# A macaron block on one core: the sequence loops of both attentions written out

## The chip, the cores and the metric

One core of a Trainium2 chip runs the whole program. The metric is the device time of one execution in microseconds, from the kernel's own runs; the profile is of one further execution. PE is TensorE (PEld its weight loads), DVE is VectorE, ACT ScalarE, POOL GpSimd, and SP the engine that issues the DMAs.

## The reference

Input x is 8 sequences of 256 tokens of 512 numbers, in 32-bit floats. Two layers follow each other, each a half feed-forward, an attention and another half feed-forward:

```python
x = x + 0.5 * L0_ffn(layernorm(x))
x = x + L0_attn(layernorm(x))     # convolution, 16 heads of 64, blocks of 128 tokens
x = x + 0.5 * L0_ffn(layernorm(x))
x = x + 0.5 * L1_ffn(layernorm(x))
x = x + L1_attn(layernorm(x))     # 32 heads of 16; 256 tokens each, causal
x = x + 0.5 * L1_ffn(layernorm(x))
```

(The second attention takes its sequence length from x, so that it is 256.) A feed-forward is `silu(gate) * up`, with a hidden width of 1376; those of layer 1 have low-rank additions to their weights, which the kernel merges into the weights once.

## The kernel before, in words

The program is written engine by engine: each of the five engines has its own list of instructions, in the order in which the code emits it, and engines wait for each other by semaphores that count up. No scheduler moves anything. There are five stages: the first feed-forward, attention 0, a chain of two feed-forwards (layer 0's second, layer 1's first), attention 1, and the last feed-forward. Every 32-bit matrix product is three products of a high and a low part.

The feed-forwards run over four groups of 512 tokens. On PE, VectorE and ScalarE three of the four groups are a hardware loop (`Fori`; two groups where an attention has already opened the first): one copy of the code and a register that counts the passes. In the trace their branches are at L320 and L317 on PE.

The attentions run over the 8 sequences. Each is software-pipelined by a function `step`: one step of attention 0 (a unit `c` of four heads) or of attention 1 (a unit `u`, 8 per sequence) does pieces of several sequences at once, so that PE always has something to do: it turns the probabilities of one unit (L814 and L1376, transposes), takes the scores of a later one (L801, L1361), weighs the values of an earlier one (L829, L1392), and does a part of a projection (L727, L1338, L1347, L1409). The same `step` exists for PE, ScalarE, VectorE and GpSimd.

`attn0_loop` and `attn1_loop` set the order. `attn0_loop` writes out the first four bodies, runs bodies 2, 3 and 4 as a loop, and writes out the last three; a body begins at step 3 of one sequence and ends with step 2 of the next. `attn1_loop` writes out two bodies, loops three times over two bodies (an odd and an even sequence, since some buffers alternate), and writes out the last; a body begins at step 2 and ends with step 1 of the next sequence. Four engines run each of these loops, each with its own branch, which the trace puts on the loop's own line: L600 for attention 0 and L1234 for attention 1.

Inside a loop the sequence number is a register. So every wait whose count depends on it, such as `pe.wait_ge(s.mx, unit)` at L1357, and every address in x that depends on it, such as `X(i, t)` in `normalise` at L1571, is worked out in registers while the kernel runs. Where the sequence number is a Python number, the count and the address stand in the instruction.

In step 5 of attention 1 PE takes scores behind two waits, the first for the queries and keys of the unit, the second for the maxima of the unit before:

```python
        if e == 0:
            pe.wait_ge(s.qk_out, KD * i + t + 1)
        if at_least(unit, 1):
            pe.wait_ge(s.mx, unit)
```

Of the kernel before, what the change touches and what calls it, by code (L numbers as in the profile page):

```python
# [11 lines left out]
NSEQ, SEQ, D = 8, 256, 512  # L12
# [577 lines left out]
def attn0_loop(engine, step):  # L590

    def body(i):
        for c in range(TURN0, C_UNITS):
            step(i, c)
        for c in range(TURN0):
            step(i + 1, c)

    for i in range(-2, 2):
        body(i)
    with engine.Fori(2, NSEQ - 3) as i:  # L600
        body(i)
    for i in range(NSEQ - 3, NSEQ):
        body(i)
# [22 lines left out]
def attn0_pool(pool, s, M, C, X, f, passes, rstd):  # L626
# [34 lines left out]
    def step(i, c):  # L661
# [8 lines left out]
        if c == 0 and exists(i):  # L670
            pool.wait_ge(s.xn, QT * i + QT)
            for t in range(QT):
                pool.tensor_tensor(X(i, t), X(i, t), M.proj_b[:, :], ALU.add).then_inc(s.x_bias, 1)

    attn0_loop(pool, step)


# [36 lines left out]
def attn0_tensor(pe, s, M, C, ps, over, merge, transposes, gate_up):  # L714
# [196 lines left out]
    pe.wait_ge(s.w_split, W0_COLS // D)  # L911
    pe.wait_ge(s.zeros, 4)
    attn0_loop(pe, step)


# [8 lines left out]
def attn0_scalar(act, s, M, C, ps, factor, token_parts):  # L924
# [77 lines left out]
    act.wait_ge(s.b_in, 32)  # L1002
    act.wait_ge(s.zeros, 4)
    attn0_loop(act, step)


# [217 lines left out]
def attn1_loop(engine, step):  # L1224

    def body(i, odd):
        for u in range(TURN1, UNITS):
            step(i, odd, u)
        for u in range(TURN1):
            step(i + 1, 1 - odd, u)  # L1230

    body(-1, 1)
    body(0, 0)
    with engine.Fori(0, NSEQ // 2 - 1) as j:  # L1234
        body(2 * j + 1, 1)
        body(2 * j + 2, 0)
    body(NSEQ - 1, 1)
    for u in range(TURN1, TURN1 + QT):
        step(NSEQ, 0, u)
# [12 lines left out]
def attn1_pool(pool, s, M, C, X, f, passes, rstd):  # L1252
# [37 lines left out]
    def step(i, odd, u):  # L1290
# [8 lines left out]
        if u == 4 and exists(i + 1):  # L1299
            bias(i + 1)  # L1300

    attn1_loop(pool, step)


# [9 lines left out]
def attn1_tensor(pe, s, M, C, ps, transposes, gate_up):  # L1314
# [98 lines left out]
    def step(i, odd, u):  # L1413
# [36 lines left out]
        if isinstance(i, int) and i == NSEQ and u < 2:  # L1450
            gate_up(u)

    attn1_loop(pe, step)


# [8 lines left out]
def attn1_scalar(act, s, M, C, ps, token_parts):  # L1464
# [71 lines left out]
    act.wait_ge(s.b_in, 64)  # L1536
    act.wait_ge(s.zeros, 1)
    attn1_loop(act, step)


# [546 lines left out]
```

## Time and profile before

| what | value |
|---|---|
| median of 3 runs | 2295.53 us (2294.06 to 2298.5) |
| profiled execution | 2293.86 us, its span 2292.1 us |
| PE busy | 2230.5 us, 97% of the span |
| VectorE, GpSimd, ScalarE busy | 45%, 34%, 31% |
| clock granted to TensorE, mean | 0.994 of full |

The span is cut by the stages: the first feed-forward to about 381 us, attention 0 to about 763, the two chained feed-forwards to about 1499, attention 1 to about 1917, the last feed-forward to the end. A busy PE is not PE at its peak, since its matmuls overlap; how far it is held up is read from the idle time before its instructions and from how long equal pieces of work take. Branches, register operations and waits are work of an engine's sequencer: they appear with a q behind the engine's name, and are not counted as busy.

### The profile page before, as it was taken

Reading aid. Unit: us, or ns where it says so; the run is one execution under the profiler, and the core shown is the slowest. Engines: PE = TensorE matmul, PEld = TensorE weight load, DVE = VectorE, ACT = ScalarE, POOL = GpSimd, SP = SyncE. Lnnn points to the kernel's source line nnn. Section 1 sums busy time; section 2 is a strip of 40 time slices with the busy share of each in tenths; the row PEclk is TensorE's granted clock in tenths of the full one; section 3 lists DMA queues with packets and bytes.
Section 4 is the critical chain, followed back from the end, with each engine's and each line's share of the span. In section 5 each row is a group of like instructions: output and inputs, shape, how many; then the busy total and the mean of one; then the engine's idle time right before and its main releaser. Section 6 shows DMA issues by size and latency. Waiting matters only on the chain.

```text
span 2292.1 us, 35944 instructions
## 1 busy us (share of the span) xinstructions
PE 2230.5 (97%) x13891; PEld 1854.1 (81%) x13891; DVE 1021.8 (45%) x2542; ACT 721.7 (31%) x1560; POOL 769.6 (34%) x670
## 2 busy tenths in 40 slices
PE   8999999899999899999999999989999998999999
PEld 7888887788888788888888888878878776888887
DVE  3323244566566432323322222377777774232221
ACT  1112111345455211211111111156666663121111
POOL 6500042234444750003700002357666667600000
PEclk9999999899999999999999999999999999999999
DMA  5200012520000220001300000100000002200000
GB/s 173 67 0 0 0 55 75 177 74 29 1 0 1 83 66 1 0 0 45 98 12 0 0 0 28 46 1 2 2 2 2 2 2 69 71 19 19 0 19 19
DMA packets 40325, 72.22 MB, mean 32 GB/s; under 512 B 5600, under 2 KB 7392, under 8 KB 40192
## 3 DMA queue, kind: packets, MB, share of 16 engines
q1 hardware_dynamic: 38960, 69.92, 9.9%
q8 instruction: 91, 1.49, 0.3%
q10 hardware_dynamic: 1232, 0.47, 0.1%
q14 instruction: 42, 0.34, 0.0%
HBM read 57.72 MB, written 12.65 MB: 31 GB/s over the span
## 4 chain that ended last, share of the span: by engine, by line
PE 86%; DVE 6%; issue 3%; POOL 2%; ACT 2%; DMA 1%; DVEq 0%; SPq 0%; POOLq 0%; ACTq 0%
PE ps L264 41%; PE ps L286 21%; PE ps L727 7%; PE ps L1338 4%; PE ps L1376 3%; PE ps L1361 2%; PE ps L1347 2%; PE ps L1392 2%; PE ps L1409 1%; PE ps L249 1%; DVE sb_a_p L1596 1%; PE ps L801 1%; POOL sb_a_p L659 1%; DVE sb_a_sums L1048 1%; PE ps L814 1%
## 5 line engine op out<-in xcount | busy, mean ns | idle before, releaser
L264 PE MATMUL ps<-sb_ffn_xT_hi,sb_ffn_gate_hi 128*128 128x512 f32 (+1 forms) x704 | 275.7, 392 | 4.6 <-DVE sb_ffn_xT_lo L389 3.1
L286 PE MATMUL ps<-sb_ffn_down_hi,sb_ffn_hT_hi 128*128 128x512 f32 (+1 forms) x704 | 276.4, 393 | 0.0
L343 ACT ACTIVATE sb_ffn_hT_hi<-sb_ffn_act 128x512 fp32r<-128x512 f32 (+1 forms) x176 | 111.2, 632 | 523.9 <-DVE sb_ffn_act L402 523.9
L264 PE MATMUL ps<-sb_ffn_xT_hi,sb_ffn_gate_lo 128*128 128x512 f32 (+1 forms) x704 | 274.9, 390 | 0.0
L264 PE MATMUL ps<-sb_ffn_xT_lo,sb_ffn_gate_hi 128*128 128x512 f32 (+1 forms) x704 | 274.8, 390 | 0.0
L264 PE MATMUL ps<-sb_ffn_xT_hi,sb_ffn_up_lo 128*128 128x512 f32 (+1 forms) x704 | 274.2, 389 | 0.0
L286 PE MATMUL ps<-sb_ffn_down_hi,sb_ffn_hT_lo 128*128 128x512 f32 (+1 forms) x704 | 274.1, 389 | 0.0
L264 PE MATMUL ps<-sb_ffn_xT_lo,sb_ffn_up_hi 128*128 128x512 f32 (+1 forms) x704 | 274.1, 389 | 0.0
L286 PE MATMUL ps<-sb_ffn_down_lo,sb_ffn_hT_hi 128*128 128x512 f32 (+1 forms) x704 | 274.1, 389 | 0.0
L264 PE MATMUL ps<-sb_ffn_xT_hi,sb_ffn_up_hi 128*128 128x512 f32 (+1 forms) x704 | 274.0, 389 | 0.0
L402 DVE SCALAR_TENSOR_TENSOR sb_ffn_act<-ps,sb_ffn_act 128x512 f32<-128x512 f32 (+1 forms) x88 | 60.8, 691 | 430.8 <-PE ps L264 430.8
L402 DVE SCALAR_TENSOR_TENSOR sb_ffn_act<-ps,sb_ffn_au,sb_ffn_act 128x512 f32<-128x512 f32 (+1 forms) x88 | 66.0, 750 | 392.5 <-PE ps L264 391.0
L163 POOL TENSOR_SCALAR sb_ffn_var_eps<-sb_ffn_mv 128x4 f32<-128x4 f32 x16 | 3.2, 199 | 685.2 <-DVE sb_ffn_mv L370 684.8
L405 DVE TENSOR_TENSOR sb_ffn_hT_lo<-sb_ffn_act,sb_ffn_hT_hi 128x512 fp32r<-128x512 f32 (+1 forms) x176 | 134.8, 766 | 122.8 <-ACT sb_ffn_hT_hi L343 122.8
L1288 POOL TENSOR_TENSOR sb_a_p<-sb_a_p,sb_a_recip 128x512 f32<-128x512 f32 (+1 forms) x128 | 185.4, 1470 | 2.6 <-DVE sb_a_recip L1611 2.6
L264 PEld LDWEIGHTS ps<-sb_ffn_xT_hi,sb_ffn_gate_hi 128*128 128x128 f32 (+1 forms) x704 | 130.8, 186 | 35.4 <-DVE sb_ffn_xT_lo L389 3.5
L264 PEld LDWEIGHTS ps<-sb_ffn_xT_hi,sb_ffn_gate_lo 128*128 128x128 f32 (+1 forms) x704 | 130.9, 186 | 29.9
L264 PEld LDWEIGHTS ps<-sb_ffn_xT_lo,sb_ffn_gate_hi 128*128 128x128 f32 (+1 forms) x704 | 131.0, 186 | 29.2
L286 PEld LDWEIGHTS ps<-sb_ffn_down_hi,sb_ffn_hT_lo 128*128 128x128 f32 (+1 forms) x704 | 132.2, 188 | 27.6
L264 PEld LDWEIGHTS ps<-sb_ffn_xT_lo,sb_ffn_up_hi 128*128 128x128 f32 (+1 forms) x704 | 130.5, 185 | 29.6
L264 PEld LDWEIGHTS ps<-sb_ffn_xT_hi,sb_ffn_up_lo 128*128 128x128 f32 (+1 forms) x704 | 130.5, 185 | 29.3
L264 PEld LDWEIGHTS ps<-sb_ffn_xT_hi,sb_ffn_up_hi 128*128 128x128 f32 (+1 forms) x704 | 130.5, 185 | 29.3
(187 smaller groups left out, 4532.6 us busy)
## 6 DMA issues: line engine op xcount, KB each, us to landing
sb_ffn_stage<-in_L_gate SPq DMA_DIRECT2D x20, 256.0 KB, 2.7
sb_ffn_stage<-in_L_up SPq DMA_DIRECT2D x20, 256.0 KB, 2.7
sb_ffn_stage<-in_L_down SPq DMA_DIRECT2D x20, 256.0 KB, 2.6
sb_ffn_stage<-merged_gate SPq DMA_DIRECT2D x20, 256.0 KB, 2.7
sb_ffn_stage<-merged_up SPq DMA_DIRECT2D x20, 256.0 KB, 2.6
sb_ffn_stage<-merged_down SPq DMA_DIRECT2D x20, 256.0 KB, 2.6
sb_a_stage<-in_a_w SPq DMA_DIRECT2D x18, 256.0 KB, 2.7
sb_x<-in_x SPq DMA_DIRECT2D x16, 256.0 KB, 3.0
```

Of the source, the lines that this page charges most:

```text
L264: last = pe.matmul(ps[0:width(m), 2 * (m % 2) + i, :], w[a][:, c:c + width(m)], M.xT[b][:, k, :], start=(k == 0 and q == 0), stop=(k == KD ...
L286: last = pe.matmul(ps[:, 4 + t, :], M.hT[a][0:width(m), m % HR, t * P:(t + 1) * P], M.down[b][0:width(m), m, :], start=(m == 0 and q == 0) ...
L343: act.activation(M.hT[0][0:r, m % HR, :], M.act[0:r, m % 2, :], ACT.Copy).then_inc(s.h_hi, 1)
L402: dve.scalar_tensor_tensor(out=a, in0=ps[0:r, 2 * (m % 2) + 1, :], scalar=scale, in1=a, op0=ALU.mult, op1=ALU.mult).then_inc(s.h, 1)
L405: dve.tensor_tensor(M.hT[1][0:r, m % HR, :], a, f32(M.hT[0][0:r, m % HR, :]), ALU.subtract).then_inc(s.h_lo, 1)
L727: last = pe.matmul(out, left(a), right(b), start=(j == 0 and q == 0), stop=(j == n - 1 and q == 2))
L1288: pool.tensor_tensor(rows_of(n, u), rows_of(n, u), per_head(M.recip, u, n), ALU.mult).then_inc(s.p, 1)
L1338: last = pe.matmul(ps[:, 7, n * SEQ:(n + 1) * SEQ], M.w[w][k][a][:, t * P:(t + 1) * P], M.xT[b][:, k, :], start=(k == 0 and q == 0), stop= ...
L1347: last = pe.matmul(ps[:, 7, t * SEQ:(t + 1) * SEQ], M.xT[a][:, k, t * P:(t + 1) * P], M.w["wv"][k][b][:, h * SEQ:(h + 1) * SEQ], start=(k ...
L1361: last = pe.matmul(ps[:, j, qt * P:(2 * qt + 1) * P], M.q[rows, t % 2, e, qt * P:(qt + 1) * P], M.k[rows, t % 2, 0:(qt + 1) * P], start=Tr ...
L1376: last = pe.transpose(ps[:, 4 + (3 * u + n) % 2, j * P:(j + 1) * P], M.p[:, u % PBUFS, j, n * P:(n + 1) * P], C.ident[:, :])
L1392: last = pe.matmul(ps[2 * HD1 * j:2 * HD1 * (j + 1), 6, kt * P:SEQ], M.vx[:, kt, UH * t + j, 2 * HD1 * e:2 * HD1 * (e + 1)], pT[:, u % 2, ...
```

## The change

The two `Fori` become Python loops over the same range, so that the bodies are written out with numbers in place of the register:

```diff
@@ -597,7 +597,7 @@
     for i in range(-2, 2):
         body(i)
-    with engine.Fori(2, NSEQ - 3) as i:
+    for i in range(2, NSEQ - 3):
         body(i)
     for i in range(NSEQ - 3, NSEQ):
         body(i)
@@ -1231,7 +1231,7 @@
     body(-1, 1)
     body(0, 0)
-    with engine.Fori(0, NSEQ // 2 - 1) as j:
+    for j in range(NSEQ // 2 - 1):
         body(2 * j + 1, 1)
         body(2 * j + 2, 0)
     body(NSEQ - 1, 1)
```

The engines execute the same matmuls, vector and scalar operations in the same order as before. What is no longer there is the branches and the register arithmetic; what is more is the instructions in memory. The loops of the feed-forwards stay.

On PE, the end of the loop of attention 1 before the change: the last matmuls of a value projection, the count and the branch back, and then the code after the loop (`sb_a_p` are the probabilities, `sb_a_wv` and `sb_a_xT` the weights and tokens of the projection).

```order
L1347 MATMUL ps<-sb_a_wv_hi,sb_a_xT_hi 128x256
L1347 MATMUL ps<-sb_a_wv_lo,sb_a_xT_hi 128x256
L1347 MATMUL ps<-sb_a_wv_hi,sb_a_xT_lo 128x256
L1234 REGISTER_ALU
L1234 COMPARE_AND_BRANCH
L1376 MATMUL ps<-sb_ident,sb_a_p 128x128 x8
```

At the same place on PE, the head of that loop, as a piece of the difference between the two kernels:

```order
 L1347 MATMUL ps<-sb_a_wv_lo,sb_a_xT_hi 128x256
 L1347 MATMUL ps<-sb_a_wv_hi,sb_a_xT_lo 128x256
-L1234 UNCONDITIONAL_BRANCH
-L1234 ISA
-L1368 REGISTER_ALU
 L1376 MATMUL ps<-sb_ident,sb_a_p 128x128 x8
-L1357 REGISTER_ALU
 L1361 MATMUL ps<-sb_a_k,sb_a_q 128x128 x4
 L1361 MATMUL ps<-sb_a_k,sb_a_q 128x256 x4
-L1382 ISA
 L1392 MATMUL ps<-sb_a_pT_186,sb_a_vx 32x256 x4
```

The branch and the register rows (REGISTER_ALU, and those ISA rows that name no tile) are gone; the matmuls stand as they stood.

On VectorE at the same place before the change, the end of a pass of the loop and what follows it (`sb_a_recip` are the reciprocals of the sums, `sb_a_pT_186` the turned probabilities):

```order
L1604 TENSOR_SCALAR sb_a_neg_max<-sb_a_mx 128x8
L1609 TENSOR_REDUCE sb_a_sums<-sb_a_p 128x4
L1611 RECIPROCAL sb_a_recip<-sb_a_sums 128x8
L1234 REGISTER_ALU
L1234 COMPARE_AND_BRANCH
```

And after it, in the middle of the written-out code, where one pass used to end and the next to begin:

```order
L1604 TENSOR_SCALAR sb_a_neg_max<-sb_a_mx 128x8
L1609 TENSOR_REDUCE sb_a_sums<-sb_a_p 128x4
L1611 RECIPROCAL sb_a_recip<-sb_a_sums 128x8
L1618 TENSOR_SCALAR sb_a_pT_186<-ps 128x4x128
L1571 SCALAR_TENSOR_TENSOR sb_a_xn<-sb_x,sb_attn_mv,sb_attn_rstd 128x512 x2
L1592 MEMSET sb_a_neg_max 128x8
```

VectorE goes from the reciprocals straight to the copy at L1618 and the normalised tokens at L1571, whose addresses no longer take register operations.

On PE in step 5 of attention 1, inside the loop before the change, with the semaphores that each row waits for (`a1_qk_out` tells of queries and keys, `a1_mx` of the maxima):

```order
L1376 MATMUL ps<-sb_ident,sb_a_p 128x128 x3
L1355 ISA
L1357 REGISTER_ALU [waits a1_qk_out]
L1361 MATMUL ps<-sb_a_k,sb_a_q 128x128 [waits a1_mx]
L1361 MATMUL ps<-sb_a_k,sb_a_q 128x128 x3
L1361 MATMUL ps<-sb_a_k,sb_a_q 128x256 x4
```

And after it, in a written-out body:

```order
L1376 MATMUL ps<-sb_ident,sb_a_p 128x128 x3
L1361 MATMUL ps<-sb_a_k,sb_a_q 128x128 [waits a1_mx,a1_qk_out]
L1361 MATMUL ps<-sb_a_k,sb_a_q 128x128 x3
L1361 MATMUL ps<-sb_a_k,sb_a_q 128x256 x4
L1392 MATMUL ps<-sb_a_pT_186,sb_a_vx 32x256 [waits a1_v_out,a1_o_lo,a1_pT_d,a1_pT_a]
```

The register row that stood between the wait for the queries and the first score is gone, and both waits stand ahead of the matmul.

## Rows read from the trace of the kernel before

**Rows 1.** The page's chain that ended last, by engine.

```profile
PE 86%; DVE 6%; issue 3%; POOL 2%; ACT 2%; DMA 1%; DVEq 0%; SPq 0%; POOLq 0%; ACTq 0%
```

**Rows 2.** Stretches, one loop pass each: us; busy (instructions): PE, PEld, DVE, ACT, POOL.

```profile
1574.60:1675.90 101.30, 98.33 (x1059) 81.07 (x1058) 79.64 (x365) 68.24 (x204) 67.85 (x53) 1.00 0.01 2
...
600.60:642.00 41.40, 41.09 (x367) 36.63 (x366) 26.17 (x39) 21.38 (x43) 17.66 (x11) 1.00 0.00 0
...
108.70:200.40 91.70, 91.70 (x415) 75.37 (x414) 28.09 (x44) 17.88 (x25) 1.21 (x2) 1.00 0.00 0
```

**Rows 3.** PE's timeline, first L1376 of sequences 2 to 7: start us, us.

```profile
1614.12 0.27 PE L1376 MATMUL ps<-sb_ident,sb_a_p 128*128 128x128 f32 x1
...
1664.75 0.27 PE L1376 MATMUL ps<-sb_ident,sb_a_p 128*128 128x128 f32 x1
...
1717.22 0.27 PE L1376 MATMUL ps<-sb_ident,sb_a_p 128*128 128x128 f32 x1
...
1767.82 0.27 PE L1376 MATMUL ps<-sb_ident,sb_a_p 128*128 128x128 f32 x1
...
1820.92 0.27 PE L1376 MATMUL ps<-sb_ident,sb_a_p 128*128 128x128 f32 x1
...
1871.53 0.27 PE L1376 MATMUL ps<-sb_ident,sb_a_p 128*128 128x128 f32 x1
```

**Rows 4.** Loop lines: engine, operation, count: min/median/max ns, first and last start.

```profile
L1234 PEldq COMPARE_BRANCH  x3: 83/3357/3386, 1674.7 to 1881.5; - x3
...
L1234 PEldq FUSED_REGOPS  x3: 78/83/88, 1573.4 to 1781.2; - x3
...
L1234 DVEq FUSED_REGOPS  x3: 102/104/104, 1574.7 to 1782.1; - x3
...
L600 PEldq COMPARE_BRANCH  x3: 76/208/217, 600.6 to 683.5; - x3
...
L320 PEldq COMPARE_BRANCH  x6: 76/210/243, 108.7 to 1404.7; - x6
```

**Rows 5.** Timeline at attention 1's first jump, PE, then DVE.

```profile
1676.61 0.28 PE L1347 MATMUL ps<-sb_a_wv_hi,sb_a_xT_lo 128*128 128x256 f32 x1
...
1678.45 1.06 PE L1376 MATMUL ps<-sb_ident,sb_a_p 128*128 128x128 f32 x8 [1.56 <-issue]
...
1681.29 0.86 PE L1392 MATMUL ps<-sb_a_pT,sb_a_vx 128*32 128x256 f32 x16 [0.91 <-DVE sb_a_pT L1618]
...
1675.86 0.20 DVE L1611 RECIPROCAL sb_a_recip<-sb_a_sums 128x8 f32<-128x8 f32 x1
...
1679.64 0.69 DVE L1618 TENSOR_SCALAR sb_a_pT<-ps 128x512 f32<-128x512 f32 x1 [3.59 <-PE ps L1376]
```

**Rows 6.** DMA queues: jump (1674.5:1684), straight code (1614:1665), attention 0's loop (600:683).

```profile
q8 instruction: 3, 0.05, 1.9%
...
q14 instruction: 2, 0.02, 0.6%
...
q8 instruction: 4, 0.07, 0.6%
...
DMA packets 0, 0.00 MB, mean 0 GB/s; under 512 B 0, under 2 KB 0, under 8 KB 0
```

**Rows 7.** PE's timeline, attention 0: first L814 of sequences 4 to 6.

```profile
610.08 0.33 PE L814 MATMUL ps<-sb_ident,sb_a_p 128*128 128x128 f32 x1
...
651.51 0.33 PE L814 MATMUL ps<-sb_ident,sb_a_p 128*128 128x128 f32 x1
...
692.95 0.33 PE L814 MATMUL ps<-sb_ident,sb_a_p 128*128 128x128 f32 x1
```

**Rows 8.** PE's timeline, attention 1: step 5 written out and looped, step 3.

```profile
1546.46 0.94 PE L1361 MATMUL ps<-sb_a_k,sb_a_q 32*128 32x128 f32 x16 [0.48 <-DVE sb_a_q L1577]
...
1647.73 0.94 PE L1361 MATMUL ps<-sb_a_k,sb_a_q 32*128 32x128 f32 x16 [0.56 <-DVE sb_a_q L1577]
...
1633.88 0.66 PE L1325 MATMUL ps<-sb_ident,sb_a_xn 128*128 128x128 f32 x4 [0.83 <-DVE sb_x L1630]
```

## The prediction

> **What bounds the kernel now.** Read the chain of waits first: 86% of the span is TensorE work, 6% VectorE, and 3% is time in which an engine waited for nothing that the profile shows [rows 1]. So an edit counts only if PE starts earlier for it. The change touches two loops, so the next view is the table of stretches, one pass of each loop per row [rows 2]. A pass of attention 1's loop (two sequences) holds 1059 matmuls and 1058 weight loads on PE in 101.3 us, with PE busy 98.3; a pass of attention 0's holds 367 and 366 in 41.4 us, busy 41.1; a feed-forward pass, which the change leaves a loop, 415 and 414. Attention 0 has 0.3 us of PE idle per pass, attention 1 some 3 us. The room is in attention 1.
>
> The timeline says where. The first transpose of each sequence (L1376) starts at the times of [rows 3]. The differences, for sequences 2 to 6, are 50.63, 52.47, 50.60, 53.10 and 50.61 us. The work of all five is the same. What sets 3 and 5 apart is the jump of the loop, which falls between their steps 1 and 2: a pass runs from step 2 of an odd sequence to step 1 of the next odd one. Sequences 2, 4 and 6 lie in the middle of a pass. The two jumps therefore cost 52.47 - 50.63 = 1.84 and 53.10 - 50.61 = 2.49 us, 4.33 together.
>
> The rows at the first jump show what the time is. PE's branch took 3357 ns in the median of three, of which the shortest (83) is the fall-through at the end, while the same branch took 208 ns in attention 0 and 210 in the feed-forward [rows 4]. PE's last matmul before it started at 1676.61, the next at 1678.45, with 1.56 us idle and no releaser but "issue" [rows 5]. VectorE ended its reciprocal at 1676.06 and did nothing until 1679.64; then PE waited another 0.91 us for VectorE's copy at L1618 [rows 5]. In the third pass the first register operation after the branch came at 1781.2 on PE and at 1782.1 on VectorE [rows 4]: VectorE's return is late too, and on the second jump it is the later one. The DMA view adds the cause: in the 9.5 us around the jump three 16 KB instruction packets came for one engine and two of 8 KB for another, while 51 us of straight running in the same pass took four of the large ones, and 83 us of attention 0's loop took none [rows 6]. So attention 1's loop is too long to be kept, its code is brought again at each jump, and PE and VectorE stand still for it; the shorter loops are kept.
>
> **The change, part by part.** *Attention 1's jumps.* Three passes of two sequences become six bodies in a row. Two taken jumps go, on four engines. What is late next at these places is known, because sequences 2, 4 and 6 run the same steps without a jump: their 50.6 us. Both jumps gone gives 4.33 us. The smallest gain would be PE's own stall alone, 2 x 1.56 = 3.1, if VectorE still came late; but in straight code VectorE has no branch to come back from, and I take 4.33.
>
> *Code that is now brought once.* The straight code is longer, and it has to be fetched while it runs. The trace has that case: the first pass of attention 1's loop is such code (its instructions had not run before), and sequence 2 in it, with four packets fetched under it, took 50.63 us, against 50.61 for sequence 6. Cost 0; the cover is that PE works some 51 / 4 = 13 us on a packet. Without that cover a packet would cost at most what it cost at the jump, 1.56 us.
>
> The Trainium skill (Runtime: NRT & Kernel Launch, section Instruction fetch mechanics) says that the sequencer streams straight code by itself, mostly hidden, in blocks of 256 instructions, and that a taken branch whose target is outside the current two blocks must wait for a fetch. The trace agrees for attention 1, not for the shorter loops: 733 PE instructions of attention 0 and 829 of the feed-forward are more than two blocks, yet their branches took 0.21 us. The same section's 128 KiB for TensorE, 2048 instructions, fits all three rows. By the two-block sentence alone attention 0's jumps would be worth something as well (the third rival below, a sum of 9.1 us); by the 128 KiB the sum is the one below.
>
> *Attention 0's jumps.* Two taken jumps go. The sequence that holds the second jump took 651.51 - 610.08 = 41.43 us from turn to turn, and the one after it, which leaves the loop without a jump and runs into written-out code, 692.95 - 651.51 = 41.44 [rows 7]. Gain 0, and no loss: that pair also shows constants against registers, and they come out alike, since PE there is full.
>
> *Register arithmetic in front of waits and addresses.* In the loops a wait for a computed count first computes it, on the engine's sequencer. Where the engine works ahead, this is hidden. It shows where PE stands at one wait and has to compute the value of the next before it can go on: in step 5 of attention 1 PE waits for the queries (L1355) and then works out the count for the maxima (L1357). Looped it idled 0.56 us there, and 0.48 in sequence 0, which is written out [rows 8]. That is 0.08 x 6 looped sequences = 0.5 us. The wait of 0.83 us in step 3 [rows 8] ends with VectorE's residual, behind work that VectorE does back to back; I count nothing there. The bounds are 0 and 1.0 (the same 0.08 at a second wait of each sequence). VectorE's and GpSimd's register operations ride under running instructions: 0. Loop entries (a register move and a jump forward on each engine) go for 0 as well: they lie under queued work like the rest.
>
> *Feed-forward loops.* Same code at other addresses: 0, and the second rival if not.
>
> Sum: 1.84 + 2.49 + 0.5 = 4.8 us. The profiled execution took 2293.86 us (span 2292.1), so it would take 2289.1. The median of the runs before, 2295.53, lies 1.7 above the profiled one; against it the forecast is 2295.53 - 4.8 = **2290.7 us**, or 0.21% less. About 0.2%, 4.6 us, is what a measurement of this kernel can tell from no change; the forecast sits on that line.
>
> **The rivals.** (1) *Only PE's stall goes.* VectorE or GpSimd turns out to be late at these places for a reason other than the jump, and 1.56 us of each is all that comes back: 3.1 us, 2292.4, no measurable change. For it: VectorE's 0.91 us wait is a second limit right behind PE's. Against it: the 50.6 us of the three sequences without a jump leave no room for such a wait.
>
> (2) *A feed-forward loop no longer stays resident* (slower). The loops of the second and third feed-forward runs move to other addresses. They have four taken jumps (one, two and one; the first run's two are not moved). If one of them had to fetch again, its branch would take 3.36 instead of 0.21 us. At attention 1's jump 1.56 of that reached PE, because matmuls were queued ahead; at worst all 3.15 does. Four jumps: 6.2 to 12.6 us, net of the gain 1.4 to 7.8 us slower; at worst 2303.3. It decides from two jumps on (6.3 against 4.8). Against it: six branches at L320, in two loops at two addresses, none above 243 ns [rows 4].
>
> (3) *Attention 0's jumps cost too.* Two jumps of the sizes seen in attention 1 are another 4.3 us, 9.1 in all: 2286.4. [Rows 6, 7] speak against it: no packets, and equal sequences.
>
> That the change does not do what it says can be left out: the order of the changed kernel has no branch of L600 or L1234.
>
> **How the numbers follow.** Forecast 0.86; rival 1, 0.07; rival 2, 0.04; rival 3, 0.03. Inside the forecast the gain lies between 4.3 and 5.3 us (the bounds of the register term), that is 2290.2 to 2291.2, and a median of three runs moves by a good microsecond (before: 2294.06 to 2298.5). The line at 4.6 us cuts it: I give 0.55 of the 0.86 to faster and 0.31 to same. Faster is then 0.55 + 0.03 = 0.58, same 0.31 + 0.07 = 0.38, slower 0.04. The range: at the top rival 1's 2292.4 and about 2 us of scatter, 2294.5; at the bottom 2290.2 less 2.5 of scatter, 2287.7.
>
> **What the profile of the changed kernel would show.** Six sequences of attention 1 from first transpose to first transpose within 50.4 to 50.7 us, none at 52 or 53; no "issue" wait of 1.5 us before L1376; a wait of about 0.48 us in place of 0.56 in step 5; attention 0's sequences still 41.4 us; the feed-forward's branches still about 0.21 us on PE. The prediction is wrong if straight code stalls on fetches (sequences above 50.7, "issue" waits spread through them), if the time of the two odd sequences stays, or if a feed-forward branch takes microseconds.

## The result

The changed kernel takes 2291.16 us in the median of 9 runs (2288.63 to 2297.18), the kernel before 2295.93 in as many on the same chip (2294.06 to 2301.72): a ratio of 0.9977 [0.9966, 0.9987], 4.8 us less. The forecast was 2290.7 us, 4.8 less. The time is in the range. It is shorter by 0.23%, with an interval from 0.13% to 0.34%: the kernel is faster, but on which side of the prediction's line of 0.2% the gain lies is not decided.

The six sequences of attention 1 in the profile after; on PE's timeline the first transpose of sequences 1 to 7 (start us, duration us):

```profile
1568.82 0.27 PE L1376 MATMUL ps<-sb_ident,sb_a_p 128*128 128x128 f32 x1
...
1619.32 0.27 PE L1376 MATMUL ps<-sb_ident,sb_a_p 128*128 128x128 f32 x1
...
1669.79 0.27 PE L1376 MATMUL ps<-sb_ident,sb_a_p 128*128 128x128 f32 x1
...
1720.28 0.27 PE L1376 MATMUL ps<-sb_ident,sb_a_p 128*128 128x128 f32 x1
...
1770.76 0.27 PE L1376 MATMUL ps<-sb_ident,sb_a_p 128*128 128x128 f32 x1
...
1821.25 0.27 PE L1376 MATMUL ps<-sb_ident,sb_a_p 128*128 128x128 f32 x1
...
1871.76 0.27 PE L1376 MATMUL ps<-sb_ident,sb_a_p 128*128 128x128 f32 x1
```

The differences are 50.50, 50.47, 50.49, 50.48, 50.49 and 50.51 us. The steps of 52.47 and 53.10 [rows 3] are gone, and the others are shorter by 0.10 to 0.16. The six together take 302.94 us, where they took 308.06 (from sequence 1's 1563.47 to [rows 3]'s 1871.53). That is 5.1 us, and all of the gain.

The stretches of after (us from:to, length, then busy time and count of PE, PEld, DVE, ACT and POOL, TensorE's granted clock, DMA share, GB/s): the opening of attention 0, the opening of attention 1, its six sequences, what follows them, and one feed-forward pass:

```profile
386.56:435.25 48.69, 37.96 (x237) 33.92 (x235) 27.67 (x50) 16.30 (x35) 5.01 (x4) 0.79 0.44 141
...
1502.80:1522.75 19.95, 16.48 (x144) 14.82 (x144) 13.70 (x69) 7.97 (x23) 10.53 (x10) 0.91 0.00 1
...
1568.82:1871.76 302.94, 294.57 (x3171) 243.18 (x3170) 237.24 (x1092) 204.47 (x612) 203.39 (x157) 1.00 0.01 2
...
1871.76:1915.54 43.78, 37.05 (x411) 28.74 (x409) 36.07 (x132) 28.56 (x80) 31.23 (x27) 1.00 0.04 12
...
109.10:200.80 91.70, 91.70 (x415) 75.36 (x413) 28.09 (x44) 17.88 (x25) 1.21 (x2) 1.00 0.00 0
```

The feed-forward pass is still 91.70 us [rows 2]. The first two rows show why this one profiled execution (2292.8 us, span 2291.0) is only 1.1 us shorter than that of before, though attention 1 gave 5.1. The openings of both attentions ran in part below the full clock, 0.79 and 0.91, and took 48.69 and 19.95 us; in the execution of before they had 0.85 and 1.00, and 46.50 and 18.51 us. No instruction of these stretches is changed. In the runs below the opening of attention 1 takes 18.5 to 20.0 us whichever loops are written out. That of attention 0 takes 46.4 to 47.3 there, also with the same code as here (a0_only and all_straight), so that 48.69 is the longest of all. For this change one execution against one is no measure; sequence against sequence is.

The page's chain by engine, its instruction queues (the third such row is that of the six sequences alone), and the feed-forward's branch (operation, count, min/median/max ns):

```profile
PE 89%; DVE 6%; ACT 2%; issue 1%; POOL 1%; DMA 1%; SPq 0%; DVEq 0%; POOLq 0%
...
q8 instruction: 92, 1.51, 0.3%
...
q14 instruction: 43, 0.35, 0.0%
...
q8 instruction: 26, 0.43, 0.6%
...
L320 PEldq COMPARE_BRANCH  x6: 76/209/246, 109.1 to 1408.5; - x6
```

"Issue" is 1% of the chain, where it was 3% [rows 1]. The fetched code is one packet more on each queue (91 and 42 before). The branch is 0.21 us as before [rows 4].

The former place of the first jump, on VectorE, and then the two waits of PE that the prediction priced for registers, in steps 3 and 5:

```profile
1680.90 0.20 DVE L1611 RECIPROCAL sb_a_recip<-sb_a_sums 128x8 f32<-128x8 f32 x1
...
1682.86 0.69 DVE L1618 TENSOR_SCALAR sb_a_pT<-ps 128x512 f32<-128x512 f32 x1 [1.75 <-PE ps L1376]
...
1639.16 0.63 PE L1325 MATMUL ps<-sb_ident,sb_a_xn 128*128 128x128 f32 x4 [0.91 <-DVE sb_x L1630]
...
1652.75 0.94 PE L1361 MATMUL ps<-sb_a_k,sb_a_q 32*128 32x128 f32 x16 [0.47 <-DVE sb_a_q L1577]
```

VectorE's copy at L1618 ends its wait for PE's transposes in both kernels, after 3.59 us [rows 5] and now after 1.75; the 0.91 us wait of PE at L1392 [rows 5] is not there any more. Step 5's wait fell from 0.56 to 0.47 us, as forecast, but step 3's rose from 0.83 to 0.91 [rows 8]. More on that below.

### The profile page after: what moved, and what is told of

The parts are those of the page before. It is cut to its first block, busy times and chain, and to the rows that moved or that the text cites. A ratio compares the mean times of both kernels' runs of the same rounds, so it can differ in the third digit from the quotient of the medians.

```text
span 2291.0 us, 35066 instructions
## 1 busy us (share of the span) xinstructions
PE 2232.8 (97%) x13891; PEld 1856.8 (81%) x13891; DVE 1021.9 (45%) x2542; ACT 720.5 (31%) x1560; POOL 767.7 (34%) x670
## 4 chain that ended last, share of the span: by engine, by line
PE 89%; DVE 6%; ACT 2%; issue 1%; POOL 1%; DMA 1%; SPq 0%; DVEq 0%; POOLq 0%
PE ps L264 42%; PE ps L286 21%; PE ps L727 8%; PE ps L1338 4%; PE ps L1376 3%; PE ps L1347 2%; PE ps L1361 2%; PE ps L1392 2%; PE ps L249 1%; PE ps L1409 1%; PE ps L801 1%; DVE sb_a_p L1596 1%; PE ps L829 1%; PE ps L814 1%; DVE sb_a_sums L1048 1%
## 5 line engine op out<-in xcount | busy, mean ns | idle before, releaser
L1288 POOL TENSOR_TENSOR sb_a_p<-sb_a_p,sb_a_recip 128x512 f32<-128x512 f32 (+1 forms) x128 | 185.4, 1470 | 2.6 <-DVE sb_a_recip L1611 2.6
```

The source lines that it names most:

```text
L1288: pool.tensor_tensor(rows_of(n, u), rows_of(n, u), per_head(M.recip, u, n), ALU.mult).then_inc(s.p, 1)
```

## Experiments

All but the last are the kernel before with the edit shown, the last (all_straight) is the changed kernel with it. Each is called by the name in brackets. The times are medians, and the ratios stand to the kernel before on the same chip; "six sequences" is the stretch from sequence 1's first transpose to sequence 7's (308.06 us before, 302.94 after), in the form of row of the stretches above.

**Which attention.** Attention 1 alone written out (a1_only), and attention 0 alone (a0_only):

```diff
-    with engine.Fori(0, NSEQ // 2 - 1) as j:
+    for j in range(NSEQ // 2 - 1):
```

> Attention 1's loop alone is written out, attention 0's stays a loop. Theory 1 (the jumps of attention 1 cost because its code is fetched again): all of the gain is here. In the trace every sequence of attention 1 takes 50.5 us from first transpose to first transpose (before: 50.6, 52.5, 53.1), the six together 302.9 instead of 308.1 us; time about 5 us under the kernel before, ratio 0.9978. Theory 2 (each loop costs about the same, by its jumps): half of the gain, 2.4 us. Theory 3 (the difference of 4.8 us is scatter between executions): attention 1's six sequences stay near 308 us.

```diff
-    with engine.Fori(2, NSEQ - 3) as i:
+    for i in range(2, NSEQ - 3):
```

> Attention 0's loop alone is written out, attention 1's stays a loop. Theory 1: no gain; attention 0's sequences take 41.4 to 41.55 us as in both kernels, attention 1's odd sequences still 52.5 and 53.1; ratio 1.000 within 0.001. Theory 2: 2.4 us faster, ratio 0.999. If the 0.1 us per sequence by which the changed kernel's attention 0 was longer (41.54 against 41.43) belongs to the written-out code, it shows here again: 124.6 instead of 124.3 us for three sequences.

Attention 1 alone: 2290.55 us, ratio 0.9974 [0.9964, 0.9984]. Its six sequences:

```profile
1564.15:1867.35 303.20, 294.78 (x3170) 243.21 (x3169) 237.35 (x1092) 204.53 (x612) 203.50 (x157) 1.00 0.01 2
```

Attention 0 alone: 2295.38 us, ratio 0.9992 [0.9983, 1.0001], no gain that can be measured. Its sequences 3 to 5 took 41.56, 41.55 and 41.51 us, where the loop's took 41.44, 41.43 and 41.43: a tenth longer each, if anything. All of the gain is attention 1's.

**What a branch costs whose code is at hand.** Each pass its own loop of one trip, so that branches and blocks stay and no jump back is taken (a1_registers):

```diff
-    with engine.Fori(0, NSEQ // 2 - 1) as j:
-        body(2 * j + 1, 1)
-        body(2 * j + 2, 0)
+    for n in range(NSEQ // 2 - 1):
+        with engine.Fori(n, n + 1) as j:
+            body(2 * j + 1, 1)
+            body(2 * j + 2, 0)
```

> Attention 1's code is written out, but each pair of bodies stands in a loop of a single trip: the counts and addresses are still worked out in registers, and no branch back is ever taken. Theory 1: the jumps are gone and with them 4.3 us; sequences 1 to 6 take 50.6 us each (the register arithmetic stays), none 52 or 53; ratio 0.998. Theory 2' (the loop costs by its registers, which are set up anew at each pass): sequences 3 and 5 still take 52.5 and 53.1 us, no gain, ratio 1.000.

2291.0 us, ratio 0.9974 [0.9965, 0.9983], six sequences in 303.09 us. On the question of registers it is inconclusive: of PE's and VectorE's register operations the trace has only the loop's own count left, presumably because with one trip the value is known when the program is built. What it does show is that branches which fall through are free, at the very places of the jumps; the loops' line has these, and no sequence is longer than 50.53 us:

```profile
L1235 PEldq COMPARE_BRANCH  x3: 67/67/76, 1676.3 to 1878.3; - x3
...
L1235 DVEq COMPARE_BRANCH  x3: 43/43/49, 1677.5 to 1879.6; - x3
```

**Which engine.** The loop of attention 1 written out for PE alone (a1_pe, the first of the two calls below), for VectorE alone (a1_dve, the second), and for both (a1_pe_dve), while the others keep theirs:

```diff
-def attn1_loop(engine, step):
+def attn1_loop(engine, step, straight=False):
...
-    attn1_loop(pe, step)
+    attn1_loop(pe, step, straight=True)
...
-    attn1_loop(dve, step)
+    attn1_loop(dve, step, straight=True)
```

> Attention 1 is written out on PE alone; ScalarE, VectorE and GpSimd keep their loops and jumps. Theory 1 in the form of the prediction (PE and VectorE both stand still at the jump): PE's own stall of 1.56 us goes, VectorE's late return remains as a wait of PE at L1392 or L1361; sequences 3 and 5 take between 51 and 52.5 us, and the gain is 1.5 to 3.1 us. Rival (PE's refetch is all of it): sequences 3 and 5 take 50.5 us, gain 5 us. Rival (VectorE's is the limit anyway): still 52.5 and 53.1.

2294.08 us, ratio 0.9988 [0.9979, 0.9997]; six sequences 307.41 us, of which sequence 3 takes 51.53 and sequence 5 53.30, the others 50.59 to 50.71. VectorE at the first jump, and PE's wait in the step behind each of the two jumps (idle us, releaser in brackets):

```profile
1677.05 0.20 DVE L1616 RECIPROCAL sb_a_recip<-sb_a_sums 128x8 f32<-128x8 f32 x1
...
1680.28 0.69 DVE L1623 TENSOR_SCALAR sb_a_pT<-ps 128x512 f32<-128x512 f32 x1 [3.02 <-issue]
...
1686.73 0.63 PE L1330 MATMUL ps<-sb_ident,sb_a_xn 128*128 128x128 f32 x4 [1.85 <-DVE sb_x L1635]
...
1789.06 1.03 PE L1330 MATMUL ps<-sb_ident,sb_a_xn 128*128 128x128 f32 x4 [2.00 <-DVE sb_x L1635]
```

PE has no branch, and VectorE is still away for 3 us. PE meets that a step later, at the tokens' transposes (L1330, which is L1325 before), where 0.83 us is usual [rows 8] and 1.85 and 2.00 stand now. The last row's 1.03 us for four transposes, in place of 0.63, has another reason; the stretch behind it, in the form above:

```profile
1789.00:1793.00 4.00, 3.94 (x37) 2.33 (x38) 2.43 (x14) 2.87 (x10) 1.87 (x2) 0.57 0.00 0
```

The granted clock fell to the lower of its two levels (1.2 GHz) for most of these 4 us, right after the wait. At the first jump of this run it stayed at 1.00. So sequence 5's 53.30 is a wait of about 1 us more than usual and a stretch at a low clock. The wait for VectorE remained as expected, but at another place than expected, and sequence 5 lies outside the 51 to 52.5 us.

> Attention 1 is written out on VectorE alone; PE keeps its loop. With PE's stall of 1.5 to 1.8 us at each of the two jumps left and VectorE's late return gone: sequences 3 and 5 take about 52.2 us each, VectorE is ready when PE comes back (no wait of PE at L1392 or L1361 beyond those of other sequences), and the gain is about 1 us, ratio 0.9995. If VectorE's return is the limit by itself, they take 50.6 us and the gain is 4.3.

2295.52 us, ratio 0.9994 [0.9984, 1.0003]; six sequences 307.62 us, sequence 3 53.02 and sequence 5 52.53, the others 50.5. That is no gain that can be measured, where about 1 us was expected. PE's branches, PE at the first jump, VectorE's copy there, the DMA rate of 1677 to 1686 us in 40 slices, and PE's register operations that end its two stands (the last start is that of the second jump):

```profile
L1239 PEldq COMPARE_BRANCH  x3: 83/3371/3857, 1677.4 to 1884.0; - x3
...
1681.65 1.06 PE L1381 MATMUL ps<-sb_ident,sb_a_p 128*128 128x128 f32 x8 [2.06 <-issue]
...
1684.68 0.86 PE L1397 MATMUL ps<-sb_a_pT,sb_a_vx 128*32 128x256 f32 x16 [1.10 <-issue]
...
1682.75 0.69 DVE L1623 TENSOR_SCALAR sb_a_pT<-ps 128x512 f32<-128x512 f32 x1 [4.00 <-PE ps L1381]
...
GB/s 0 0 0 0 0 0 0 0 73 0 0 0 0 0 0 0 0 0 0 0 0 73 0 0 0 0 0 0 0 0 0 0 0 0 0 0 0 0 0 0
...
L1239 PEldq FUSED_REGOPS  x3: 78/83/88, 1576.4 to 1784.4; - x3
...
L1387 PEldq FUSED_REGOPS  x3: 51/51/51, 1579.4 to 1787.5; - x3
```

VectorE waits for PE now, and its copy ends at 1683.44. Yet PE starts the matmuls that need it at 1684.68, after 1.10 us that the trace puts down to "issue". The 16 KB packets say what it is: they start at 1678.9 and 1681.9, and PE's sequencer goes on at 1681.25 (out of the branch) and 1684.46 (the register operation ahead of these matmuls), 2.4 and 2.6 us after each. PE therefore stands twice at a jump: at the branch, and again some fifty instructions on, presumably where the first packet ends. The expectation had no such wait of PE's own. The other jump does the same (packets at 1782.0 and 1785.1, PE at 1784.33 and 1787.53).

> Attention 1 is written out on PE and VectorE; ScalarE and GpSimd keep loops and jumps. If the cost of a jump is the code fetched again, and only PE's and VectorE's code is too long to be kept, the jumps of the other two cost nothing: all six sequences at 50.5 us, the gain that of attention 1 written out on all four, 5 us, ratio 0.9976. If each engine's jump costs its share, sequences 3 and 5 stay above 51.

2291.12 us, ratio 0.9977 [0.9966, 0.9988]; all six sequences at 50.53 us. ScalarE and GpSimd keep their loops, and their branches are still there:

```profile
1566.76:1869.96 303.20, 294.77 (x3171) 243.18 (x3170) 237.35 (x1092) 204.83 (x612) 203.50 (x157) 1.00 0.01 2
...
L1239 ACTq COMPARE_BRANCH  x3: 40/45/45, 1680.1 to 1882.2; - x3
...
L1239 POOLq COMPARE_BRANCH  x3: 40/45/50, 1673.2 to 1875.4; - x3
```

That is the whole gain. The jumps of ScalarE and GpSimd cost nothing here; those of PE and VectorE have to go together, since with either left sequences 3 and 5 stay 0.9 to 2.7 us above the others.

**Is it the length of the pass?** Attention 1's pass made shorter (a1_short: its projections as one product of high parts in place of three, which leaves out two thirds of their work; at L1337, L1346 and L1408), and attention 0's made longer on PE (a0_double, a0_triple and a0_five: its projections and convolutions computed two, three and five times over, the last time counting; at L725, here for two):

```diff
-                for q, (a, b) in enumerate(PASSES):
+                for q, (a, b) in enumerate(PASSES[:1]):
...
-        for j, (left, right) in enumerate(pairs):
+        for j, (left, right) in 2 * list(enumerate(pairs)):
```

> The kernel before with less code in attention 1's loop on PE: the projections of attention 1 (queries, keys, values, output) take the product of the high parts alone, one matmul in place of three, so the low parts are left out and the output is not the reference's. A pass on PE falls from 2112 to 1664 matmuls and weight loads; loops of 829 are kept, 2112 is not. If the length is what decides and the limit lies between 1664 and 2112, PE's branch at L1234 takes 0.2 us in place of 3.4 and no instruction packet of 16 KB comes in the second and third pass. If the limit is below 1664, it still takes about 3 us and packets keep coming. If the stall has nothing to do with length, 3.4 us. VectorE's code is the same, so its return stays 2.8 us late in any case.

2246.63 us (one run). PE's pass, counted in the trace from branch to branch, is now 1664 matmuls and weight loads and 113 instructions of the sequencer, 1777 in place of 2225. It is not kept:

```profile
L1234 PEldq COMPARE_BRANCH  x3: 83/4332/4741, 1656.4 to 1837.6; - x3
...
q8 instruction: 19, 0.31, 0.8%
```

The second row is the queue's packets over the last two passes.

> The kernel before, loops kept, but each projection and convolution of attention 0 on PE is computed twice in a row into the same place (the second time replaces the first). A pass of attention 0's loop then holds some 1080 matmuls and weight loads on PE in place of 732; the code of the other engines is as before. What is read is PE's branch at L600 (0.21 us in the median before) and the instruction packets. If the length of a pass decides whether its code is kept, and the limit lies above 1120 (sequencer's instructions counted in), the branch stays at 0.21 us; if it lies between 870 and 1120, the branch takes 3 to 5 us and PE's packets keep coming in passes 2 and 3. If something other than length sets attention 1's loop apart, 0.21 us. The whole becomes longer by the added work of eight sequences, and this is not the question.

> The same with each projection and convolution computed three times: some 1430 matmuls and weight loads per pass on PE, 1470 with the sequencer's. By length alone the branch at L600 takes 0.21 us if the limit lies above 1470, and 3 to 5 us if it lies below; attention 1's loop cut to 1777 was not kept, so the limit is below that. By the rival (not length), 0.21 us.

> The same with each computed five times: some 2120 matmuls and weight loads per pass on PE, 2165 with the sequencer's, about as many as attention 1's loop has. This tells length from its rival by itself: by length PE's branch at L600 takes 3 to 5 us on both jumps and 16 KB packets come in every pass, while VectorE's, whose pass is as short as before, stays at its own short return; if something else in attention 1's loop (its four engines fetching at once, its place in memory) made it late, PE's branch stays at 0.21 us here.

2465.63, 2631.77 and 2991.05 us (one run each, longer by the work added). The trace counts 1121, 1469 and 2165 PE instructions per pass, the sequencer's among them. The branch on PE in the three kernels (in the last also VectorE's, and PE's queue over the last two passes):

```profile
L600 PEldq COMPARE_BRANCH  x3: 76/208/232, 689.7 to 817.6; - x3
```

```profile
L600 PEldq COMPARE_BRANCH  x3: 76/208/222, 790.6 to 963.6; - x3
```

```profile
L600 PEldq COMPARE_BRANCH  x3: 83/3345/3802, 999.6 to 1263.8; - x3
...
L600 DVEq COMPARE_BRANCH  x3: 50/56/56, 1002.6 to 1266.8; - x3
...
q8 instruction: 20, 0.33, 0.5%
```

At 1121 and 1469 the code is kept: 0.21 us, and no instruction packet in the second and third pass. At 2165 the same loop, at the same point of the program and with the other engines' code as before, takes 3.35 and 3.80 us, and 20 packets come in the last two passes. On PE length is the cause. These edits also move PE's later code in memory, but that does not decide: attention 1's loop, behind longer code of attention 0 in a0_only, a0_double, a0_triple and a0_five, takes 3.36 to 3.91 us at every jump. By attention 0's loop alone the limit on PE lies between 1469 and 2165 executed instructions; with a1_short, if both loops have the same limit, between 1469 and 1777.

Place does seem to count for ScalarE, whose loop of attention 1 has 283 instructions. In a0_only its sequencer went on 2.49 and 2.65 us after its two branches, with two 8 KB packets more at each jump than in the kernel before. In every other run that leaves ScalarE this loop it went on after 0.21 or 0.22 us. The loop is the same; what differs is that the code ahead of it is longer. So a loop near the limit can be kept in one program and fetched again in another.

What the miss costs is a different matter. PE's timeline of the last kernel where it comes back from the first jump, and from the second:

```profile
1002.76 0.28 PE L842 MATMUL ps<-sb_a_oT_hi,sb_a_w_lo 128*128 128x256 f32 x1
...
1003.08 0.38 PE L727 MATMUL ps<-sb_a_cv_hi,sb_a_w_hi 128*128 128x256 f32 x1
...
1135.50 0.38 PE L727 MATMUL ps<-sb_a_cv_hi,sb_a_w_hi 128*128 128x256 f32 x1 [0.49 <-issue]
```

The first branch began at 999.55 and took 3.35 us, but 3.5 us of matmuls were queued ahead of it, and PE went on with next to no gap; the second, of 3.80 us, showed 0.49. At attention 1's jump the same 3.36 us cost 1.56 [rows 5], as about 2.2 us were queued.

**No loop at all.** The feed-forwards' loops on PE, ScalarE and VectorE written out like those of the attentions (all_straight; one of the five loops):

```diff
-            with pe.Fori(0, NG - 1) as i:
+            for i in range(NG - 1):
```

> The changed kernel with the feed-forwards' loops written out as well (no loop left on any engine). By theory 1 the feed-forward's jumps cost nothing, because that code is kept: group to group still 91.7 us, and the time that of the changed kernel, ratio to before 0.9977 within 0.001. It is also the test of the slower side: if straight code stalled when it is fetched, every group would show it; 5172 more PE instructions are 20 more packets of 16 KB, at 1.56 us each 31 us more. If each taken jump of the feed-forwards cost 0.2 us of PE, 1.2 us would be gained.

2291.78 us, ratio 0.9977 [0.9968, 0.9986], with six sequences in 303.09 us. More code is fetched, 111 packets against 92, and it shows nowhere:

```profile
1566.13:1869.22 303.09, 294.69 (x3171) 243.17 (x3170) 237.32 (x1092) 204.33 (x612) 203.33 (x157) 1.00 0.01 2
...
q8 instruction: 111, 1.82, 0.3%
```

## Why the prediction was right, and where it was not

*Where the time is.* Right. Attention 1's two jumps cost it, attention 0's none, and a1_only and a0_only show it separately.

*The jumps of attention 1, 4.33 us.* Right in size. Sequences 3 and 5 fell by 1.98 and 2.61 us, and 0.10 to 0.16 is what the other sequences lost too. The floor under it was wrong: "The smallest gain would be PE's own stall alone, 2 x 1.56 = 3.1". With PE's stall gone and VectorE still late (a1_pe) sequence 3 keeps 0.9 of its 1.84 us, so that under a microsecond comes back there, not 1.56: PE comes earlier to a place where it waits for VectorE. (This is read from the trace; the medians of these runs, 2.8 us apart with an interval of 0.7 to 4.8, cannot tell.) The first rival, 2292.4 us, has a true core, since VectorE is a second limit right behind PE; but what makes it late is its own jump, which goes with the change.

Two rows were misread. The 0.91 us before L1392 [rows 5] was put down to VectorE's copy, as the profile names it. In a1_dve VectorE is not late, and the wait is there all the same. It is PE's own, the second wait for code: in the kernel before, too, the packets start at 1675.6 and 1678.7, PE's sequencer goes on at 1678.05 and 1681.07, and VectorE's copy had ended at 1680.33. The DMA rate of 1674.5 to 1684 us there, in 40 slices (69 is a packet of PE, 34 one of VectorE):

```profile
GB/s 0 0 0 0 69 0 0 0 0 0 34 0 0 0 0 0 0 69 0 0 34 0 0 0 0 0 0 0 0 0 0 0 0 0 0 0 69 0 0 0
```

And VectorE's 3.59 us before that copy [rows 5] were not its own code to the end: its sequencer was back at 1678.83, and the copy then waited for PE's transposes, which ended at 1679.51. VectorE's late return was hidden behind PE's, and came out where PE's was taken away.

*Why attention 1's loop is fetched again.* For PE "too long to be kept" is now shown, by attention 0's loop made as long. The prediction set beside it the Trainium skill (Runtime: NRT & Kernel Launch, section Instruction fetch mechanics), whose 2048 instructions for TensorE fitted the three loops at hand. The runs narrow it: a pass of 1777 was not kept, 1469 was. The measurement decides, and on this kernel some 1470 are known to be safe. The section's other sentence, that a taken branch out of the current two blocks waits for a fetch, would have had attention 0's loop of 773 instructions stall; the traces of a0_double and a0_triple disagree with it up to 1469. For VectorE the section has 512 instructions: its pass here has 462 and was not kept (2.7 to 3.0 us from branch to next instruction). That its length is the reason was not tried. ScalarE's 283 were kept in the kernel before and not in a0_only.

*Straight code costs nothing.* Right. 26 packets came to PE under the six sequences, and none of them shows; with no loop left at all the time is the same.

*Register arithmetic, 0.5 us.* Within its bounds, at the wrong place. It measured 5.12 - 4.33 = 0.8 us (bounds 0 to 1.0). The 0.08 us of PE's step 5 are real (0.56 to 0.47), but PE then comes earlier to step 3 and waits 0.08 longer for VectorE's residual (0.83 to 0.91): a1_pe has both, and its undisturbed sequences are no shorter than before. What shortens them is VectorE, which was priced at 0 as riding "under running instructions". In step 4 its residual waits for PE, and its register operations came between that and its start. In a1_dve, sequence 2, the residual (L1635, before L1630):

```profile
1642.37 0.69 DVE L1635 TENSOR_TENSOR sb_x<-ps,sb_x 128x512 f32<-128x512 f32 x1 [0.43 <-PE ps L1414]
```

It waits 0.43 us, where a1_pe and the kernel before have 0.54 and 0.55. In that sequence step 4 is 6.63 us with VectorE written out, and 6.73 (a1_pe) and 6.74 (before) without it: 0.11 us, or 0.7 us in six sequences.

*Attention 0, 0.* Right within a tenth of a microsecond per sequence, in the other direction: its three sequences together took 124.3 to 124.4 us looped and 124.5 to 124.6 written out. Why was not tried.

*The feed-forward's loops, 0.* Right: 0.21 us per branch and 91.7 us per group. The second rival did not come, in this kernel or in any of the runs.

*The sum.* 5.1 us less in attention 1 and 0.3 more in attention 0 make 4.8, the forecast and the difference of the medians. That all three agree to a tenth is luck: the two misses of 0.3 us cancel, and the interval of the measurement is 3.0 to 7.8 us.

## What to carry to other kernels

A hardware loop cost nothing that could be measured here as long as its code stayed: look at the instruction queue in its second pass, not at whether there is a loop. On PE the branch's own duration tells as well. On VectorE and ScalarE the branch is short either way (0.04 to 0.07 us), and the wait stands between it and the engine's next register operation. Where the code does not stay, the price is what the engine lacks in queued work at the jump, and another engine's return may lie hidden behind it; take the loop from both, or put the jump behind long queued work. When register arithmetic goes, look for the gain on the engine that idles and then works out an address, and check whether the next wait takes it back.

## What was not expected of the hardware

- The length at which PE's code is kept lies between 1469 (kept in attention 0) and 1777 instructions (not kept in attention 1). ScalarE's same 283 instructions were kept in one program and not in another (a0_only).
- A fetch at a jump is paid in two pieces: 1.56 to 2.06 us at the branch and 1.1 us about fifty instructions on (a1_dve), each 2.3 to 2.6 us after its packet starts. The second piece is not there in every program: in a0_only PE waited 1.90 and 1.70 us at the branches and not again behind them. Where 3.5 us of matmuls were queued, a branch of 3.35 us cost PE next to nothing (a0_five).
- A wait can cost more than its length: after the 2.00 us wait of a1_pe the granted clock was 0.57 over 4 us. In a0_only, in the 8 us around the first jump, it was 0.76 and 0.81, and that sequence took 53.41 us. In the kernel before, whose clock stayed at 1.00 there, it took 52.47, although PE waited longer (1.56 and 0.91 us, against 1.90). It does not happen at every jump.
